# The fp32r front of an attention and gating block replaced by a plain fp32 one, with small filling matmuls

## Chip, cores and metric

One Trainium2 chip, eight NeuronCores, one launch. The work is split by batch: 16 batches, two per core, and no core talks to another. The metric is device time in microseconds of the slowest core.

## What is computed

Two blocks in a row on x of shape (16, 256, 256), both with a residual. The first is attention over a second sequence:

```python
query = seq2 + b_self
key   = concat([seq1 + b_prev, seq2 + b_self])
value = concat([seq1, seq2])
q, k, v = query @ Wq + bq, key @ Wk + bk, value @ Wv + bv      # 16 heads of 16
score_prev = q . k[:l1] * SCALE, masked by seq_len1            # all keys of seq1
score_self = (q * k[l1:]).sum(-1) * SCALE                      # only the query's own key of seq2
attn = softmax([score_prev, score_self]) . [v[:l1], v of itself]
x = x + attn @ Wo + bo
```

The second gates x by a sigmoid of x and of its exponential moving average, modulates it for 16 time constants, runs 16 moving averages, blends them, gates again, projects and normalises. The inputs are scaled so that scores need more than bf16's precision.

## The kernel before, in words

Each core does its two batches (b = 0, 1). Every engine has a program of its own, written out by hand in one order, and semaphores join them. Eight PSUM banks (m, s, o, x, two of each) are given out by the list `uses`: a name's bank is free when the semaphore count of its previous user has come.

The front: SP loads columns of small vectors, the weights wq, wk, wv and the inputs x2t and xt (transposed, 128 partitions by two blocks of 256). TensorE runs `WARM` = 7 filling matmuls, `bias_q`, `WARM_LATER` = 5 more, then the projections. Each projection is a `split_product`: both operands are cut into a top part (low bits masked off by VectorE, copied to fp32r by ScalarE) and a rest (VectorE or POOL), and three fp32r matmuls (top by rest, rest by top, top by top) stand for one. Since x and x2 are taken without the vectors b_prev and b_self, two `bias_product`s work out what these add. The order on TensorE is q0, k0, q1, k1, ks0 (keys of the second sequence), vs0, vp0, the self scores of batch 0, ks1, vs1, and then the maxima.

Scores need precision, so q and k are cut into three bf16 parts each (high, mid, low: `q_parts`, `k_parts`, `lower_q`, `lower_k`), and DMAs stack six pairs of parts with mask and maximum rows into `q_stack` and `k_stack` (`stack_parts`, on SP, k's high part of batch 0 on POOL). `max_scores(b, h)` forms a head's scores with queries on the partitions, VectorE takes the row maxima (`maximum`, L941), `top_parts` cuts them in parts, TensorE turns them (`top_rows`), ScalarE copies them out (`top_copy`), and SP puts them into q_stack (`stack_max`). `scores(b, h)` then forms the scores with keys on the partitions and the maximum already taken off, ScalarE exponentiates (`weights`, L753), and `values(b, g)` multiplies four heads at a time with the values (L479).

The order of TensorE from there: 16 maxima of batch 0, with vp1, self1 and top rows between them and a filling matmul after each other one; then maxima of batch 1 beside scores of batch 0; then scores of batch 1 with the output side of batch 0 between them (`between`); then the second block for both batches. Before the last output projection six filling matmuls (`FILLING`) bridge VectorE's work.

Of the kernel before, what the change touches and what calls it, by code (L numbers as in the profile page):

```python
# [45 lines left out]
DVE_BIAS, DVE_EXP, DVE_BLEND, DVE_NEAR, DVE_DONE = 6, 11, 16, 22, 24  # L46
ACT_EXP = 7
POOL_VALUES, POOL_ROWS, POOL_FAR = 6, 8, 11

WARM, WARM_LATER = 7, 5  # L50
# [20 lines left out]
def build(nc, d, out):  # L71
    ctx = ExitStack()
    with ctx:
# [13 lines left out]
        counts = {"pe_max": H, "pe_top": 2, "pe_score": H, "pe_av": 4, "pe_on": 2, "pe_near": CH, "pe_far": 2, "pe_out": 2, "top_t_ready": 2, "probs_ready": H, "o_ready": 2, "max_ready": H, "top_chain": 12, "num_chain": 5, "mod_chain": 3, "near_prod": CH, "states_ready": 2, "norm_chain": 7, "near_added": CH - 1}  # L87
# [4 lines left out]
        def part_of(room, n):  # L92
# [5 lines left out]
        wq_parts, wk_parts, wv_parts = ([sb(f"w{n}_{part}", [P, NB, E], F32R) for part in ("top", "rest")]  # L98
                                        for n in "qkv")
# [11 lines left out]
        bias_q, bias_kp, bias_ks, bias_o = (sb(n, [P, NB]) for n in ("bias_q", "bias_kp", "bias_ks", "bias_o"))  # L111
# [23 lines left out]
        def col(name, n=0):  # L135
# [5 lines left out]
        x_parts, x2_parts = ([[sb(f"{n}_{part}{b}", [P, NB, T], F32R) for part in ("top", "rest")] for b in range(B)]  # L141
                             for n in ("x", "x2"))
# [29 lines left out]
        wq_bits, wk_bits, wv_bits = o_t[:, 0:NB, :], o_t[:, NB:2 * NB, :], temporal  # L172
# [16 lines left out]
        loaded_cols, loaded_wq, loaded_wk, loaded_wv, loaded_ident, loaded_mask, loaded_consts, loaded_rest, stack_consts = (  # L189
            sem(n) for n in ("loaded_cols", "loaded_wq", "loaded_wk", "loaded_wv", "loaded_ident", "loaded_mask", "loaded_consts",  # L190
                             "loaded_rest", "stack_consts"))
        x2_in, x_in, q_stacked, k_stacked, mask_stacked, max_stacked0, max_stacked1, stored = (
            pair(n) for n in ("x2_in", "x_in", "q_stacked", "k_stacked", "mask_stacked", "max_stacked_a",
# [5 lines left out]
        wq_cut, wk_cut, wv_cut, wq_copied, wk_copied, wv_copied, wq_rested, wk_rested, wv_rested = (  # L199
            sem(f"w{n}_{what}") for what in ("cut", "copied", "rested") for n in "qkv")  # L200
# [7 lines left out]
        x2_copied, x_copied = (pair(n) for n in ("x2_copied", "x_copied"))  # L208
        q_high, k_high, q_mid, k_mid = (sig(n) for n in ("q_high", "k_high", "q_mid", "k_mid"))
        q_ready, k_ready, v_ready, v_self_ready, self_score_ready, top_t_ready, self_p_ready, \  # L210
            probs_ready, o_ready, attn_t_ready, hid_ready, soma_ready, gate_g_ready, mod_th_ready, mod_n_th_ready, \
            mod_top_ready, gated_n_ready, gate_t_ready = (sig(n) for n in (
                "q_ready", "k_ready", "v_ready", "v_self_ready", "self_score_ready",
# [3 lines left out]
        x2_cut, x_cut, x2_rested, x_rested = (pair(n) for n in ("x2_cut", "x_cut", "x2_rested", "x_rested"))  # L217
# [16 lines left out]
        uses = [("bias_q", 0, o_bank[0], (set_up, 0, 4)), ("bias_k", 0, o_bank[1], (set_up, 0, DVE_BIAS)), ("q", 0, x_bank[0], (q_ready, 0, 1)),  # L234
                ("k", 0, x_bank[1], (k_ready, 0, 1)), ("ks", 0, s_bank[0], (self_prod_ready, 0, 1)),
                ("vs", 0, s_bank[1], (v_self_ready, 0, 1)), ("vp", 0, o_bank[1], (v_ready, 0, 1)),
                ("self", 0, o_bank[0], (self_score_ready, 0, 1)),
                ("q", 1, m_bank[0], (q_ready, 1, 1)), ("k", 1, m_bank[1], (k_ready, 1, 1))]
        uses += [(f"m{h}", 0, m_bank[h % 2], (max_ready, 0, h + 1)) for h in range(H)]
        uses += [("ks", 1, x_bank[0], (self_prod_ready, 1, 1)), ("vs", 1, x_bank[1], (v_self_ready, 1, 1)),  # L240
                 ("vp", 1, x_bank[0], (v_ready, 1, 1)), ("self", 1, x_bank[1], (self_score_ready, 1, 1)),
                 ("filling", 0, s_bank[1], (v_self_ready, 0, 1)), 
                 ("top0", 0, x_bank[0], (top_t_ready, 0, 1)), ("top1", 0, x_bank[1], (top_t_ready, 0, 2))]
        uses += [(f"a{h}", 0, s_bank[h % 2], (probs_ready, 0, h + 1)) for h in range(H)]
        uses += [(f"m{h}", 1, m_bank[h % 2], (max_ready, 1, h + 1)) for h in range(H)]
        uses += [("av0", 0, o_bank[0], (o_ready, 0, 1)), ("av1", 0, o_bank[1], (o_ready, 0, 2)),
                 ("top0", 1, x_bank[0], (top_t_ready, 1, 1)), ("top1", 1, x_bank[1], (top_t_ready, 1, 2)),
                 ("blend", 0, x_bank[0], (set_up, 0, DVE_NEAR)), ("bias_o", 0, x_bank[1], (set_up, 0, DVE_DONE))]
        uses += [(f"a{h}", 1, s_bank[h % 2], (probs_ready, 1, h + 1)) for h in range(H)]
        uses += [("av0", 1, o_bank[0], (o_ready, 1, 1)), ("av1", 1, o_bank[1], (o_ready, 1, 2))]  # L250
        for b, four in ((0, m_bank + x_bank), (1, s_bank + o_bank)):
# [32 lines left out]

        def over_blocks(row):
            return row[:, :].unsqueeze(1).to_broadcast([P, NB, E])
# [8 lines left out]

        def stack_parts(eng, b, part, stack, ready, done, side, parts=range(NPARTS)):

            for n in parts:
                wait(eng, ready[n], b, 1)
                for at, pairs in enumerate(PARTS):  # L300
                    if pairs[side] == n:
                        eng.dma_start(stack[b][at:MASK_ROW:len(PARTS), :, :], part[b][n]).then_inc(done[b], 16)

        @block.sync
        def _(sp_eng):
# [17 lines left out]
            def same_rows(stack, row, src, done):  # L323

                n = src.shape[0]
                sp_eng.dma_start(stack[row:row + n, :, :], src.unsqueeze(1).to_broadcast([n, H, T])).then_inc(done, 16)

            def other_rows(b):

                same_rows(q_stack[b], MASK_ROW, one_row[:, :], stack_consts)  # L330
                same_rows(k_stack[b], TOP_ROW, minus_rows[:, :], stack_consts)
                same_rows(k_stack[b], MASK_ROW, mask_rows[b:b + 1, :], mask_stacked[b])

            def stack_max(b, e):

                wait(sp_eng, top_t_ready, b, e + 1)
                dst = q_stack[b][TOP_ROW:TOP_ROW + NPARTS, :, :].rearrange("r (h e) t -> r h e t", e=NB)[:, :, e, :]
                sp_eng.dma_start(dst, top_t[b][:, e, :]).then_inc(max_stacked[e][b], 16)

            sp_eng.wait_ge(set_pool, POOL_ROWS)  # L340
            other_rows(0)
            other_rows(1)
            stack_parts(sp_eng, 0, q_part, q_stack, (q_high, q_mid, q_low), q_stacked, 0)
            stack_parts(sp_eng, 0, k_part, k_stack, (k_high, k_mid, k_low), k_stacked, 1, (1, 2))
            stack_parts(sp_eng, 1, q_part, q_stack, (q_high, q_mid, q_low), q_stacked, 0)
            stack_parts(sp_eng, 1, k_part, k_stack, (k_high, k_mid, k_low), k_stacked, 1)
            for name, dst in loads_rest:
                load(dst, name, loaded_rest)
            for b in range(B):
                for e in range(NB):  # L350
                    stack_max(b, e)
# [7 lines left out]
        def _(pe):  # L359
# [16 lines left out]
            def bias_product(name, w, first, n):  # L376

                for e in range(NB):
                    last = product(bank_of[name, 0][:, n * e:n * e + n], lambda k: w[:, k, blk(e)],
                                   lambda k: cols[:, first + k:first + k + NB * (n - 1) + 1:NB], range(NB))  # L380
                last.then_inc(set_pe, 1)

            def split_product(name, done, b, lhs, rhs):

                dst = bank(name, b)
                (lt, lr), (rt, rr) = lhs, rhs
                for n in range(NB):
                    for k in range(NB):
                        for i, (x, y) in enumerate(((lt, rr), (lr, rt), (lt, rt))):
                            last = mm(dst[:, E * n:E * n + E], x[:, k, blk(n)], y[:, k, :], start=(k == 0 and i == 0),  # L390
                                      stop=(k == NB - 1 and i == 2))
                last.then_inc(done.sem, 1)

            def projected(name, done, b, weights, rows):

                dst = bank(name, b)
                for e in range(NB):
                    last = product(dst[:, T * e:T * e + T], lambda k: weights[:, k, blk(e)], lambda k: rows[:, k, :],
                                   range(NB))
                last.then_inc(done.sem, 1)  # L400
# [12 lines left out]
            def q_of(b):  # L413
                pe.wait_ge(x2_copied[b], 1)
                pe.wait_ge(x2_rested[b], 1)
                split_product("q", pe_q, b, wq_parts, x2_parts[b])
# [53 lines left out]
            def values(b, g):  # L470

                wait(pe, probs_ready, b, 4 * g + 4)
                if g == 0:
                    wait(pe, v_ready, b, 1)
# [109 lines left out]
            for _ in range(WARM):  # L584
                keep_warm(o_bank[1])
# [839 lines left out]
```

## Time and profile before

| | |
|---|---|
| median of 3 runs | 125.66 us (125.26 to 125.66) |
| profiled execution | 125.37 us |
| its span, slowest core | 123.6 us (cores: 121.6 to 123.6) |
| TensorE matmul busy | 106.6 us, 86% |
| TensorE weight load busy | 76.9 us, 62% |
| VectorE busy | 82.8 us, 67% |
| ScalarE busy | 52.6 us, 43% |
| POOL busy | 40.1 us, 32% |

The span runs from the first to the last instruction on a core. Busy times of TensorE come from pipelined instructions, whose records overlap; distances between starts tell more than durations. In the profile's rows a line number can be a helper's: L372 is any fp32 product, L390 any split product, L411 a filling matmul, L446 the maximum's scores, L466 the scores, L479 the values, L488 the transposes of the sums.

### The profile page before, as it was taken

Reading aid. Unit: us, or ns where it says so; the run is one execution under the profiler, and the core shown is the slowest. Engines: PE = TensorE matmul, PEld = TensorE weight load, DVE = VectorE, ACT = ScalarE, POOL = GpSimd, SP = SyncE. Lnnn points to the kernel's source line nnn. Section 1 sums busy time; section 2 is a strip of 40 time slices with the busy share of each in tenths; the row PEclk is TensorE's granted clock in tenths of the full one; section 3 lists DMA queues with packets and bytes.
Section 4 is the critical chain, followed back from the end, with each engine's and each line's share of the span. In section 5 each row is a group of like instructions: output and inputs, shape, how many; then the busy total and the mean of one; then the engine's idle time right before and its main releaser. Section 6 shows DMA issues by size and latency. Waiting matters only on the chain.

```text
span 123.6 us, 1987 instructions; the slowest of 8 cores (121.6 to 123.6 us)
## 1 busy us (share of the span) xinstructions
PE 106.6 (86%) x701; PEld 76.9 (62%) x701; DVE 82.8 (67%) x186; ACT 52.6 (43%) x106; POOL 40.1 (32%) x57
## 2 busy tenths in 40 slices
PE   5899999996867979996899898797999999899830
PEld 1469999983622435452675465576779988798410
DVE  2389937519799897986685992156997266709671
ACT  4144686692651047784767541637311212020200
POOL 6427406000341003000039920008364828541120
PEclk9999999999995599999999999999999999999997
DMA  3894037877785000000000000000000000000202
GB/s 59 192 325 103 15 92 227 257 213 211 185 290 191 4 5 0 7 0 4 5 4 0 0 5 0 0 0 0 0 0 5 3 3 0 0 0 0 85 0 85
DMA packets 6905, 7.95 MB, mean 64 GB/s; under 512 B 1486, under 2 KB 4880, under 8 KB 6896
## 3 DMA queue, kind: packets, MB, share of 16 engines
q1 hardware_dynamic: 6688, 7.44, 21.1%
q0 software_dynamic: 208, 0.40, 1.2%
q8 instruction: 5, 0.08, 0.3%
q14 instruction: 4, 0.03, 0.1%
HBM read 4.03 MB, written 0.52 MB: 37 GB/s over the span
## 4 chain that ended last, share of the span: by engine, by line
PE 59%; DVE 15%; issue 10%; POOL 5%; DMA 3%; ACT 3%; POOLq 1%; DVEq 0%; SPq 0%; ACTq 0%
PE x_bank L390 8%; PE o_bank L479 7%; PE o_bank L372 6%; DVE row_max L941 6%; PE x_bank L372 6%; PE m_bank L446 5%; PE s_bank L466 5%; POOL qk_room L1325 4%; DMA soma_room<-in_wq 3%; PE m_bank L523 3%; PE m_bank L390 2%; PE s_bank L390 2%; PE o_bank L411 2%; DVE qf L1001 2%; PE m_bank L372 2%
## 5 line engine op out<-in xcount | busy, mean ns | idle before, releaser
L753 ACT ACTIVATE probs<-s_bank 128x512 f32<-128x512 f32 x32 | 18.4, 597 | 16.7 <-PE s_bank L466 16.4
L941 DVE TENSOR_REDUCE row_max<-m_bank 128x2 f32<-128x512 f32 x32 | 21.2, 688 | 6.2 <-PE m_bank L446 6.1
L446 PE MATMUL m_bank<-k_stack,q_stack 97*128 97x256 bf16 x64 | 14.1, 307 | 4.1 <-DVE row_max L941 3.5
L446 PEld LDWEIGHTS m_bank<-k_stack,q_stack 97*128 97x128 bf16 x64 | 4.7, 103 | 12.9 <-DVE row_max L941 10.6
L466 PE MATMUL s_bank<-q_stack,k_stack 100*128 100x256 bf16 x64 | 11.7, 274 | 0.9 <-ACT probs L753 0.7
L479 PE MATMUL o_bank<-probs,v_ones 128*32 128x256 f32 x128 | 8.6, 385 | 1.6 <-ACT probs L753 1.6
L1316 POOL TENSOR_TENSOR state_in<-far_in,mod_n 128x512 f32<-128x512 f32 (+1 forms) x4 | 4.6, 1168 | 12.0 <-DVE mod_n L1015 12.0
L466 PEld LDWEIGHTS s_bank<-q_stack,k_stack 100*128 100x128 bf16 x64 | 5.4, 99 | 4.6 <-ACT probs L753 2.9
L1325 POOL TENSOR_TENSOR qk_room<-qk_room 128x448 f32<-128x448 f32 (+2 forms) x6 | 5.9, 978 | 7.1 <-DVE qk_room L1044 7.0
L411 PE MATMUL o_bank<-warm 128*128 128x512 bf16 x18 | 6.9, 545 | 1.4 <-DVE warm L1104 1.4
L1325 POOL TENSOR_TENSOR qk_room<-qk_room,v_self 128x384 f32<-128x384 f32 (+3 forms) x8 | 5.9, 743 | 2.6 <-DVE v_self L1044 1.4
L479 PEld LDWEIGHTS o_bank<-probs,v_ones 128*32 128x32 f32 x128 | 3.3, 109 | 4.8 <-ACT probs L753 2.8
L411 PE MATMUL s_bank<-warm 128*128 128x512 bf16 x13 | 6.3, 485 | 0.0
L1334 POOL TENSOR_SCALAR soma_room<-blend,pow_col 128x256 f32<-128x256 f32 x2 | 1.1, 554 | 15.7 <-DVE blend L1176 15.7
L1306 POOL TENSOR_TENSOR self_pv<-v_self,self_p 128x512 f32<-128x512 f32 x2 | 2.5, 1242 | 9.4 <-issue 9.4
L1295 POOL TENSOR_TENSOR far_in<-consts,sp 128x768 f32<-128x768 f32 x1 | 1.5, 1491 | 12.0 <-DVE sp L1148 12.0
L411 PEld LDWEIGHTS o_bank<-warm 128*128 128x128 bf16 x18 | 2.2, 134 | 4.3 <-issue 2.2
L1001 DVE TENSOR_TENSOR_SCAN qf<-sp_u,x1t 128x256 f32<-128x256 f32 x4 | 4.7, 1210 | 0.0
L1329 POOL TENSOR_TENSOR rstd<-var_eps,minus_half 128x2 f32<-128x2 f32 x2 | 1.4, 706 | 8.7 <-DVE var_eps L1086 8.7
L1026 DVE SCALAR_TENSOR_TENSOR kf<-qf,x1t 128x512 f32<-128x512 f32 x2 | 1.6, 824 | 3.8 <-ACT qf L800 3.8
L703 ACT ACTIVATE x_top<-x_bits 128x512 fp32r<-128x512 f32 x4 | 2.5, 630 | 3.3 <-DVE x_bits L898 3.3
L975 DVE TENSOR_TENSOR den<-s_bank,self_p 128x16 f32<-128x16 f32 x2 | 0.3, 170 | 4.9 <-PE s_bank L488 4.9
(297 smaller groups left out, 282.0 us busy)
## 6 DMA issues: line engine op xcount, KB each, us to landing
q_stack<-qk_room SPq DMA_DIRECT2D x12, 128.0 KB, 2.9
k_stack<-qk_room SPq DMA_DIRECT2D x9, 128.0 KB, 2.4
x2t<-in_x2t SPq DMA_DIRECT2D x2, 256.0 KB, 5.5
xt<-in_xt SPq DMA_DIRECT2D x2, 256.0 KB, 6.1
wg<-in_wg SPq DMA_DIRECT2D x1, 512.0 KB
out<-result SPq DMA_DIRECT2D x2, 256.0 KB, 2.0
k_stack<-qk_room POOLq DMA_DIRECT2D x3, 128.0 KB, 3.3
soma_room<-in_wq SPq DMA_DIRECT2D x1, 256.0 KB, 3.9
```

The source lines that it names most:

```text
L372: ins = mm(dst, lhs(k), rhs(k), start=(k == (kbs[0] if first is None else first)), stop=(k == (kbs[-1] if last_of is None else last_of)))
L390: last = mm(dst[:, E * n:E * n + E], x[:, k, blk(n)], y[:, k, :], start=(k == 0 and i == 0), stop=(k == NB - 1 and i == 2))
L411: mm(dst[:, :], warm[:, 0:P], warm[:, :], start=True, stop=True)
L446: last = mm(dst[:, T * t:T * t + T], q_stack[b][rows, slot(h), blk(t)], k_stack[b][rows, slot(h), :], start=True, stop=True)
L466: last = mm(dst[:, T * k:T * k + T], k_stack[b][rows, slot(h), blk(k)], q_stack[b][rows, slot(h), :], start=True, stop=True)
L479: last = mm(dst[32 * j:32 * j + 32, T * (g % 2):T * (g % 2) + T], v_ones[b][:, k, h, :], probs[:, h % 8, k, :], start=(k == 0), stop=(k == ...
L523: last = mm(dst[:, T * e:T * e + T], wg[:, k, blk(e)], x1t[b][:, k, :] if k < NB else ctx_t[:, k - NB, :], start=(k == 0), stop=(k == 2 * ...
L753: fn(probs[:, h % 8, :, :], halves(bank_of[f"a{h}", b]), ACT.Exp).then_inc(probs_ready.sem, 1)
L941: v.reduce_max(row_max[b][:, :, h], halves(bank_of[f"m{h}", b]), AX.X).then_inc(max_ready.sem, 1)
L1001: last = v.tensor_tensor_scan(ctx_t[:, c, :], sp_u[:, 0:1].to_broadcast([P, T]), x1t[b][:, c, :], 0.0, ALU.mult, ALU.add)
L1316: last = g.tensor_tensor(state_in[:, lo:hi, :], far_in[:, lo:hi, :], mod_n[:, k, :].unsqueeze(1).to_broadcast([P, hi - lo, D]), ALU.mult)
L1325: g.tensor_tensor(rows, rows, near_p[n % len(near_p)][:, :, 0:CH - n], ALU.add).then_inc(near_added.sem, 1)
```

## The change

The split of the projections' operands goes, with its buffers, semaphores and bias products. VectorE adds b_self to x2 and b_prev to x (`shifted`) and TensorE multiplies in plain fp32 from the loaded weights. `SCALE` moves from q into the exponentials. High parts of q and k are taken by ScalarE straight from PSUM with the bias, block by block, and the residuals by VectorE from PSUM; for batch 1 the low parts are POOL's. Constant and mask rows of the stacks are issued by ScalarE and POOL, the tops by ScalarE after their copy. Five of the remaining loads are issued before the stacks of batch 1, four after the first tops have landed. The order on TensorE becomes q0, k0, ks0, vp0, q1, k1, self0, and then one loop of 32 + `LAG` steps: scores run 14 steps behind the maxima, products of batch 1 and vs0 stand in quarters between the maxima, and values are split in two halves. Scores 6 to 17 use three banks in place of two. Filling matmuls: 14 at the start, none between the maxima, six near the end, each of 32 rows and 32 columns in place of 128 and 128, over the same 512 columns.

```diff
-WARM, WARM_LATER = 7, 5
+LAG = 14
+THREE = range(6, 18)
+WARM = 14
...
             def keep_warm(dst):
 
-                mm(dst[:, :], warm[:, 0:P], warm[:, :], start=True, stop=True)
...
+                mm(dst[0:32, :], warm[0:32, 0:32], warm[0:32, :], start=True, stop=True)
+
+            def by_block(name, done, b, weights, rows, es):
+
+                for e in es:
+                    if b == 0:
+                        bank(f"{name}{e}", b)
+                    elif e == 0:
+                        bank(name, b)
+                    product(block_of(name, b, e), lambda k: weights[:, k, blk(e)], lambda k: rows[:, k, :], range(NB))\
+                        .then_inc(done.sem, 1)
+
+            def q_of(b, es=range(NB)):
+                pe.wait_ge(queries_ready[b], 1)
+                by_block("q", pe_q, b, wq, queries[b], es)
...
+            pe.wait_ge(set_dve, 1)
+            for _ in range(WARM):
+                keep_warm(o_bank[1])
+            pe.wait_ge(loaded_wq, 16)
+            q_of(0)
+            pe.wait_ge(loaded_wk, 16)
+            k_of(0)
+            ks_of(0)
+            pe.wait_ge(loaded_wv, 16)
+            vp_of(0)
+            q_of(1)
+            k_of(1)
+            pe.wait_ge(loaded_ident, 48)
+            self_of(0)
+
+            def quarters(first, product_of, b):
+                return {first + NB * n + k: (product_of, b, (n,), (k,)) for n in range(NB) for k in range(NB)}
+
+            after_max = {**quarters(0, ks_of, 1), **quarters(4, vs_of, 0), **quarters(8, vs_of, 1),
+                         **quarters(13, vp_of, 1)}
+            after_score = {5: [lambda: top_rows(0, 1)], 12: [lambda: top_rows(1, 0)],
+                           20: [lambda: top_rows(1, 1)], 21: [blend_rows], 22: [lambda: sums_natural(0)],
+                           23: [output_bias], 25: [lambda: attended(0)], 27: [lambda: attention_out(0)],
+                           29: [lambda: hidden(0)], 30: [lambda: input_gate(0)]}
+            for n in range(B * H + LAG):
+                if n >= LAG:
+                    s = n - LAG
+                    scores(s // H, s % H)
+                if n < B * H:
+                    max_scores(n // H, n % H)
+                    if n in after_max:
...
+                        product_of, b, ns, ks = after_max[n]
+                        product_of(b, ns, ks)
+                    if n == 9:
+                        top_rows(0, 0)
+                    if n == 12:
+                        self_of(1)
+                if n >= LAG:
+                    if s >= 5 and s % 4 in (1, 2):
+                        values((s // 4 - 1) // 4, (s // 4 - 1) % 4, s % 4 - 1)
...
+            shifted(queries, x2t, "b_self", x2_in, queries_ready, 0)
+            shifted(keys, xt, "b_prev", x_in, keys_ready, 0)
+            middle_q(0)
+            middle_k(0)
             lower_q(0)
-            middle_k(0)
             lower_k(0)
-            self_products(0)
-            lower_q(1)
-            middle_k(1)
...
+            shifted(queries, x2t, "b_self", x2_in, queries_ready, 1)
+            shifted(keys, xt, "b_prev", x_in, keys_ready, 1)
...
+            blend_maximum()
+            self_products(0)
+            middle_q(1)
+            blend_softmax()
+            for n in range(B * H):
+                maximum(n // H, n % H)
+                if n == 1:
+                    middle_k(1)
+                if n == 5:
                     self_products(1)
```

## Rows read from the trace of the kernel before

**Rows 1.** Spans and mean granted clock of the cores, the quickest and the slowest.

```profile
core 1: 121.6 us, clock 0.965
...
core 3: 123.6 us, clock 0.967
```

**Rows 2.** Chain of waits, core 3: start us, us, engine, tile, line, instructions.

```profile
5.21 1.84 PE o_bank L372 x8
...
9.21 2.56 PE x_bank L390 x12
11.77 1.50 PE o_bank L372 x8
...
19.05 2.82 PE s_bank L390 x24
...
23.27 0.79 PE o_bank L430 x8
...
26.99 0.25 PE m_bank L446 x2
...
51.48 1.00 PE o_bank L479 x16
...
60.38 1.09 PE m_bank L488 x8
...
79.09 1.09 PE s_bank L488 x8
...
107.24 1.80 PE o_bank L372 x8
```

**Rows 3.** Timeline of TensorE, core 3: start us, us, operation, tiles, shapes, count.

```profile
1.45 3.17 PE L411 MATMUL o_bank<-warm 128*128 128x512 bf16 x7 [1.45 <-DVE warm L1104]
...
16.05 0.40 PE L390 MATMUL m_bank<-x_top,wq_rest 128*128 128x256 f32 x1
...
16.52 0.28 PE L390 MATMUL m_bank<-x_top,wq_rest 128*128 128x256 f32 x1
...
43.84 0.38 PE L466 MATMUL s_bank<-q_stack,k_stack 100*128 100x256 bf16 x2
...
49.09 0.39 PE L446 MATMUL m_bank<-k_stack,q_stack 97*128 97x256 bf16 x2
...
52.41 0.39 PE L446 MATMUL m_bank<-k_stack,q_stack 97*128 97x256 bf16 x2
...
114.50 1.46 PE L411 MATMUL o_bank<-warm 128*128 128x512 bf16 x6
116.32 1.99 PE L372 MATMUL s_bank<-wout,mixed 128*128 128x256 f32 x8 [0.36 <-DVE mixed L1074]
```

**Rows 4.** Page, costliest groups: busy us, mean ns, idle before and releaser.

```profile
L753 ACT ACTIVATE probs<-s_bank 128x512 f32<-128x512 f32 x32 | 18.4, 597 | 16.7 <-PE s_bank L466 16.4
L941 DVE TENSOR_REDUCE row_max<-m_bank 128x2 f32<-128x512 f32 x32 | 21.2, 688 | 6.2 <-PE m_bank L446 6.1
```

**Rows 5.** Timeline of TensorE, core 7, the later fillings and a split matmul.

```profile
5.29 1.24 PE L411 MATMUL o_bank<-warm 128*128 128x512 bf16 x5
...
7.63 0.28 PE L390 MATMUL x_bank<-x_top,wq_rest 128*128 128x256 f32 x1
```

**Rows 6.** Busy us (instructions) of PE, PEld, DVE, ACT, POOL; granted clock, DMA share, GB/s.

```profile
35.00:40.00 5.00, 4.07 (x18) 1.45 (x19) 4.90 (x13) 1.29 (x5) 1.50 (x1) 0.68 0.72 240
40.00:45.00 5.00, 4.76 (x22) 2.09 (x19) 4.22 (x10) 0.69 (x2) 0.00 (x0) 0.64 0.02 6
```

**Rows 7.** Timeline of VectorE, core 3: the first cut of x2.

```profile
6.68 0.43 DVE L898 TENSOR_SCALAR x_bits<-x2t 128x512 int32<-128x512 int32 x1 [0.35 <-DMA x2t<-in_x2t]
```

**Rows 8.** Timeline of ScalarE, core 3: q out of PSUM with its bias.

```profile
13.12 0.82 ACT L708 ACTIVATE qf<-x_bank,bias_q 128x256 f32<-128x256 f32 x2
```

**Rows 9.** Timeline of SP's queue, core 3, and the page's DMA issues (us to landing).

```profile
22.56 3.75 SPq L302 DMA_DIRECT2D q_stack<-qk_room  x6
...
q_stack<-qk_room SPq DMA_DIRECT2D x12, 128.0 KB, 2.9
```

More of the change, by code:

```diff
@@ L140, in build @@
         xt, x2t = each("xt", [P, NB, T]), each("x2t", [P, NB, T])
-        x_parts, x2_parts = ([[sb(f"{n}_{part}{b}", [P, NB, T], F32R) for part in ("top", "rest")] for b in range(B)]
-                             for n in ("x", "x2"))
+        keys, queries = each("keys", [P, NB, T]), each("queries", [P, NB, T])
         x_bits, x2_bits = sb("x_bits", [P, NB, T]), sb("x2_bits", [P, NB, T])
@@ L239, in build @@
[L239 to L250, printed above, removed]
@@ L252, in build @@
+        for b, four in ((0, m_bank + x_bank[::-1]), (1, s_bank + o_bank)):
             later = [("on0", num_chain, 2), ("on1", num_chain, 4), ("at", attn_t_ready, 1), ("wo", x1_ready, 1),
@@ L374, in product, with part_of_product, projected, natural @@
                 return ins
[L376 to L400, printed above, removed]
+            def part_of_product(name, done, b, lhs, rhs, n, ks):
+                dst = bank(name, b) if n == 0 and 0 in ks else bank_of[name, b]
+                last = product(dst[:, E * n:E * n + E], lhs, rhs, ks, 0, NB - 1)
+                if n == NB - 1 and NB - 1 in ks:
+                    last.then_inc(done.sem, 1)
+            def projected(name, done, b, weights, rows, es=range(NB), ks=range(NB)):
+                for e in es:
+                    part_of_product(name, done, b, lambda k: weights[:, k, blk(e)], lambda k: rows[:, k, :], e, ks)
+            def natural(name, done, b, rows, weights, ts=range(NB), ks=range(NB)):
+                for t in ts:
+                    part_of_product(name, done, b, lambda k: rows[:, k, blk(t)], lambda k: weights[:, k, :], t, ks)
             def flipped(name, done, b, src):
@@ L646, in output_bias @@
                 last.then_inc(set_pe, 1)
-            values(0, 3)
-            between = {1: [lambda: top_rows(1, 1)], 2: [lambda: sums_natural(0)], 3: [blend_rows], 4: [output_bias],
-                       7: [lambda: attended(0)], 9: [lambda: attention_out(0)],
-                       12: [lambda: hidden(0)], 14: [lambda: input_gate(0)]}
-            for h in range(H):
-                scores(1, h)
-                if h >= 5 and h % 4 == 1:
-                    values(1, h // 4 - 1)
-                for stage in between.get(h, ()):
-                    stage()
@@ L660, in _ @@
+            for k in range(NB):
+                values(1, 3, k)
             sums_natural(1)
@@ L895, in at, with shifted, middle @@
                 assert done[0] == mark, (done[0], mark)
[L897 to L909 removed]
+            ALL = (slice(None),) * 3
+            def shifted(dst, whole, name, loaded, ready, b):
+                dve.wait_ge(loaded[b], 16)
+                for k in range(NB):
+                    last = v.tensor_scalar(dst[b][:, k, :], whole[b][:, k, :], col(name, k), None, ALU.add)
+                last.then_inc(ready[b], 1)
+            def middle(b, name, bias, part, res, high, res_made, mid):
                 if b:
                     wait(dve, mid, b - 1, 1)
[L912 removed]
+                for e in range(NB):
+                    wait(dve, high, b, e + 1 if b == 0 else NB)
+                    v.scalar_tensor_tensor(res[:, e, :], block_of(name, b, e), bias[:, e:e + 1], part[b][0][:, e, :],
+                                           ALU.add, ALU.subtract).then_inc(res_made.sem, 1)
             def lower(b, part, res, mid, low):
@@ L1293, in _, with lower @@
             pool.wait_ge(loaded_consts, 32)
-            pool.wait_ge(set_dve, DVE_BIAS + 2)
+            pool.wait_ge(set_dve, DVE_SOFT)
+            def lower(part, res, mid, low):
+                wait(pool, mid, 1, 1)
+                g.tensor_tensor(part[1][2], res[:, :, :], part[1][1], ALU.subtract).then_inc(low.sem, 1)
+            lower(q_part, q_res, q_mid, q_low)
             step(g.tensor_tensor(far_in[:, :, :], c_far_e, sp[:, 0:D].unsqueeze(1).to_broadcast([P, 6 * CH, D]),
```

402 lines of the change are left out of this document (156 added, 246 removed).

## Prediction

> **What bounds the kernel now.** I read the spans of the cores first, then the chain of waits from its start, then TensorE's timeline, and only then the other engines, where the chain leaves TensorE. The slowest core needs 123.6 us, the quickest 121.6 [rows 1]. The chain [rows 2] is nearly all TensorE. From 5.2 to 27.0 us it never leaves it: bias products, then projections, twelve or twenty-four instructions at a time. Then come the marks by which I make the sum: the first maximum matmul (m_bank, L446) at 27.0, the first score matmul (s_bank, L466) at 43.8 [rows 3], the transposes of batch 0's sums (L488) at 60.4 and of batch 1's at 79.1, and the end at 123.6. Between 27.0 and 43.8 the chain alternates with VectorE: 16 maxima take 16.8 us, though one costs VectorE only 0.69 us [rows 4] and TensorE about a quarter of a microsecond. From 43.8 on TensorE is the bound again.
>
> TensorE's clock belongs to the same picture. In the chain 12 split matmuls of 256 columns take 2.56 us early, 0.213 us each, and 24 of them take 2.82 us later, 0.118 each [rows 2]: first the 1.2 GHz level, then 2.4. On core 3 the low level lasted to 16 us: one split matmul is recorded with 0.40 us at 16.05 and with 0.28 at 16.52 [rows 3]. On core 7 the five later fillings went from 0.43 us each (as the first seven, 3.17 us in all [rows 3]) to 0.25, and its split matmuls show 0.28 from 7.6 us on [rows 5]. So it is the front of the slowest core that pays most for the low level. In 40 to 45 us the granted clock is 0.64 [rows 6], low again for part of the stretch, while VectorE set the pace and fillings stood between the maxima.
>
> **The change part by part, front.** Removed: cutting every operand into two fp32r parts (VectorE, ScalarE, POOL), three matmuls per product, and the two bias products, 1.84 + 1.50 us in the chain [rows 2]. In their place VectorE adds the bias vectors to x and x2, and plain fp32 matmuls read the weights as loaded. Four fp32 matmuls of 256 columns (a whole projection) take 1.80 us in the chain [rows 2]; the split projection takes 2.82 / 2 = 1.41. Each projection so costs 0.3 to 0.4 more at the high level. I take 1.75. At the low level no row shows an fp32 projection; doubling, as 0.118 to 0.213 nearly does, gives 3.4 as one end and 1.75 the other.
>
> Start of the work: 14 fillings from 1.45 [rows 3] are over by 7.4 at 0.43 each, earlier if the clock rises under them. x2 is there at 6.7 us [rows 7], on some cores 0.8 later; two additions take about 0.5, a 512-column cut being 0.43 [rows 7]. First projection at 7.6. In TensorE's order stand q0, k0, ks0, vp0, q1, k1 and the self sums (0.79 [rows 2]) ahead of the first maximum: 7.6 + 6 x 1.75 + 0.8 = 18.9. The other chain that must be ready is the stack of parts. k0's second block ends at 11.2. ScalarE has then q's two high blocks, q's middle part and k's two high blocks, 0.4 each [rows 8] and 0.6 for a part (as an exponential of that size [rows 4]), so k is high at 11.9; VectorE's residual 12.4, ScalarE's middle copy 13.0; SP issues k middle, q low, k low, four DMAs at 0.62 each [rows 9], to 15.5, and the last lands 2.9 later [rows 9]: 18.4. TensorE is the later one. x and x2 of batch 1 are shifted on VectorE behind both lower parts, at about 14.3, when TensorE comes to q1 at 14.7: nothing lost, but only 0.4 to spare. First maximum at 19.2 with 0.3 for slips, against 27.0: 7.8 less.
>
> **Maximum stage.** Batch 1's ks, vs and vp and batch 0's vs now stand as single fp32 matmuls (0.43 each) between the maxima; the fillings there go. TensorE per step: 0.23 + 0.43 = 0.66; VectorE 0.61 (0.69 less overlap). The first score comes after 14 maxima, not 16 (LAG). VectorE: softmax of the blend and the residual of q1 before the first maximum, to 20.2; 14 x 0.61 = 8.5; a wait for k1's high part and its residual, 1.5; self_products(1) 0.85; top_parts 1.2: 32.2, and the score goes about a step ahead. I take 12.0 us for this stage, so 31.2, 4.8 less than the 16.8 of before. Were each maximum to cost as much as now, 14 x 16.8 / 16 = 14.7; that is the other end. Queued behind k1's wait is VectorE's third maximum, and for that TensorE waits; it is counted in the 1.5.
>
> **Maxima and scores together.** Eighteen steps instead of 15, then four scores up to batch 0's transposes. Four steps of both, with one group of values, take 52.41 - 49.09 = 3.32 us, 0.83 each; the group alone takes 1.00 in one piece [rows 2, 3], and the changed kernel splits it in two and gives the scores a third bank in the middle. The bare TensorE work is 0.23 + 0.23 + 0.25 = 0.71. I take 0.77 x 18 = 13.9, three matmuls of vp at 0.43 = 1.3, the transposes of the tops 0.4, and four scores with their values 2.9: 18.5, against 16.5 of before. 2.0 more; at 0.83 it would be 3.1 more, at 0.71 0.9. ScalarE takes over the four DMAs of the tops, some 0.7 each; it has 18 exponentials of 0.60 [rows 4], 10.8 in all, and about 3 of other work, and stays under 15.
>
> **To the second transposes.** 18.7 us before (79.1 - 60.4). Four scores (0.9) and one group of values (1.0) have moved ahead of it. The chain through blend, attention output and hidden rows is left as it is. 16.5, 2.2 less. Its cover is the POOL's near weights; these start a step earlier than before.
>
> **Tail.** 44.5 us with the same instructions; the six small fillings still last about 0.21 each, as the large ones do there [rows 3]. Nothing either way.
>
> **The sum.** -7.8 - 4.8 + 2.0 - 2.2 = -12.8: span 110.8. Outside the span lie 125.37 - 123.6 = 1.8, and the median of the runs is 0.3 above the profiled one: 112.9, called 113.0.
>
> **The rule weighed at the fillings.** The rows show that being recorded busy isn't enough: eight one-column matmuls (1.84 us busy in [rows 2]) stand before the first projection, and that still ran at 1.2 GHz, on core 3 like the next. Whether a filling of 32 rows and 32 columns, 512 streamed, counts as the 128 by 128 one does, no row shows. The Trainium skill, "TensorE: Matmul & The Clock Gate", section on the clock gate, says that the throttle is released by how busy the array has been and that transpose mode doesn't count in the same way; busyness would make the small fillings as good as large ones (113.0), and a measure of active cells would not (next paragraph). By that rule the forecast stands; no run so far tests it.
>
> **Rivals.**
> (a) The small fillings don't raise the clock. Then the front begins at 1.2 GHz at 7.6 and is dense. Core 3 shows what that costs: its dense work began at 9.2 and it was slow to 16. Taking 4 to 7 us of low clock, TensorE does 2 to 3.5 us less of work: 2.8, so 115.8; and if the gap of the six tail fillings (114.50 to 116.32 [rows 3]) lets the clock fall, up to 1.7 more, 117.5. For it: 1/16 of the array. Against it: the stream of columns is the same.
> (b) The interleaving doesn't pay: 14.7 in the maximum stage and 0.83 per step, 2.7 + 1.1 more than forecast, 116.8. For it: VectorE's order is strict, and k1's parts may come later than I think. Against: the vacant TensorE time in 27 to 43 us.
> (c) Slower than before. The clock stays low through the front and the maxima, since TensorE waits for VectorE in every step and no large filling is left. At 1.2 GHz a step costs 0.45 + 0.86 = 1.3 us on TensorE against VectorE's 0.61, so TensorE would lose a microsecond for every two at the low level. It takes 25 us of low clock to eat the 12.8; from there on the kernel is slower, and 35 us of it give 113.0 + 17.5 = 130.5. The longest low stretch after the front in the trace is the one inside [rows 6], below 8 us. For it: fillings missing. Against: fp32 matmuls are long and fill two thirds of each step.
> (d) The change doesn't shorten the front: the parts' DMAs queue behind the rest of the loads, and the first maximum comes at 24 rather than 19.2: 117.8.
>
> **How the numbers follow.** Forecast 0.50; (a) 0.27; (b) 0.13; (d) 0.06; (c) 0.04. The forecast's own bounds are +-2.5 (0.71 or 0.83 a step, 3.3 less or 1.5 more elsewhere). The range has to reach (a) and (b): 109.8 to 118.0. Faster by over 0.5%: all but (c), 0.95; within 0.5% (about what a measurement of this kernel can tell from no change) 0.01; slower 0.04.
>
> **What would show it.** Right: first maximum at 19 to 20 us on every core, no fp32 projection above 2 us in the front, first score near 31, the L488 transposes near 50 and 66, tail 44.5. Wrong for the fillings: projections of 3.4 us after 7.6 us, first maximum at 21 to 23. Wrong for (b): idle TensorE in front of m_bank released by row_max as now, and steps of 0.83 or more. A granted clock of 0.5 in the maximum stage would speak for (c). What would make the prediction wrong as a whole is a tail that isn't 44.5, since I carry it over unexamined.

## The result, and the profile after

The changed kernel took 131.44 us, median of 3 runs (131.31 to 131.47), against 125.66 before: 1.0466 times as long, with a 95% interval of 1.0418 to 1.0514. Ratios, here and below, leave out executions in which one die ran over 1% longer than the other or the whole over 1.5% longer than the fastest, so a ratio can differ a little from the quotient of two medians. The forecast was 113.0. The profiled execution took 131.44 us too, with a span of 129.6 on its slowest core.

The page of the changed kernel, parts 1, 2 and 5:

```profile
span 129.6 us, 1829 instructions; the slowest of 8 cores (126.9 to 129.6 us)
...
PE 117.6 (91%) x634; PEld 81.3 (63%) x634; DVE 74.5 (57%) x178; ACT 48.6 (38%) x99; POOL 41.7 (32%) x63
...
PEclk9999988888888888888888875888888888888887
...
L929 DVE TENSOR_REDUCE row_max<-m_bank 128x2 f32<-128x512 f32 x32 | 21.3, 689 | 5.9 <-PE m_bank L450 5.5
L740 ACT ACTIVATE probs<-s_bank 128x512 f32<-128x512 f32 x28 | 16.2, 597 | 14.2 <-PE s_bank L470 13.4
```

The row of the clock is the one to read. From the sixth slice (some 16 us) to the end the granted clock never returns to full. An exponential (L740, 597 ns) and a maximum (L929, 689 ns) cost what they did [rows 4]; it is TensorE that has become slower. The cores, the quickest and the slowest:

```profile
core 0: 126.9 us, clock 0.837
core 1: 129.6 us, clock 0.828
```

The mean clock was 0.965 to 0.967 in [rows 1], and it is 0.825 to 0.838 on all eight cores now. Windows of core 1 (busy us of PE, PEld, DVE, ACT, POOL with counts; granted clock, DMA share, GB/s) show that this is one fixed value:

```profile
10.00:15.00 5.00, 5.00 (x19) 4.14 (x18) 2.10 (x5) 2.28 (x6) 0.43 (x2) 1.00 0.76 131
15.00:20.00 5.00, 5.00 (x23) 4.33 (x22) 3.46 (x10) 3.06 (x9) 1.94 (x5) 0.91 0.84 244
20.00:25.00 5.00, 5.00 (x29) 4.12 (x28) 3.55 (x10) 2.32 (x7) 1.76 (x2) 0.81 0.69 210
...
120.00:125.00 5.00, 4.40 (x16) 2.19 (x14) 2.54 (x6) 0.84 (x2) 0.01 (x1) 0.81 0.14 52
```

It is 0.81 from 17.6 us on this core (16.7 to 20.9 on the others) until TensorE's last work, but for one fall to 0.50 from 77 to 81 us. The two cores of a pair fell within about 0.2 us of each other: cores 2 and 3 at 16.9 and 16.7, cores 4 and 5 at 20.7 and 20.9. Below, "the level" means this 0.81. It is neither 1.2 nor 2.4 GHz, and no stretch of the kernel before stays at it. TensorE's timeline on core 1, with the places that answer to [rows 3]:

```profile
1.44 6.15 PE L398 MATMUL o_bank<-warm 32*32 32x512 bf16 x14 [1.44 <-DVE warm L1095]
7.52 3.78 PE L368 MATMUL x_bank<-queries,soma_room 128*128 128x256 f32 x8
...
13.64 1.89 PE L368 MATMUL o_bank<-queries,mixed 128*128 128x256 f32 x8
...
19.09 2.27 PE L368 MATMUL s_bank<-keys,mixed 128*128 128x256 f32 x8
...
22.16 0.42 PE L450 MATMUL m_bank<-k_stack,q_stack 97*128 97x256 bf16 x2
...
35.50 0.44 PE L470 MATMUL s_bank<-q_stack,k_stack 100*128 100x256 bf16 x2
...
58.91 1.28 PE L493 MATMUL m_bank<-ident,o_t 128*128 128x128 f32 x8
...
77.47 1.92 PE L493 MATMUL s_bank<-ident,o_t 128*128 128x128 f32 x8 [0.72 <-ACT o_t L746]
...
122.01 2.39 PE L368 MATMUL s_bank<-wout,mixed 128*128 128x256 f32 x8
```

The profile records a plain fp32 matmul as two, so the four of a projection stand as x8. Three speeds of such a projection stand here: 3.78 us (q0, 1.2 GHz), 1.89 (ks0, 2.4 GHz), 2.27 (k1, at the level, 1.20 times 1.89). The column of the granted clock reads 1.00 in the first windows whatever the pace, here as in the kernel before, so the low level at the start has to be read from durations. The chain is TensorE as in [rows 2], only stretched; a step of eight such records that took 1.80 there takes 2.10 to 2.12 in the second block now:

```profile
7.59 3.71 PE x_bank L368 x8
...
58.98 1.21 PE m_bank L493 x8
...
107.47 2.12 PE s_bank L368 x8
```

### The profile page after: what moved, and what is told of

Read it like the earlier page. It is cut to its first block, busy times and chain, and to the rows that moved or that the text cites. A ratio compares the mean times of both kernels' runs of the same rounds, so it can differ in the third digit from the quotient of the medians.

```text
span 129.6 us, 1829 instructions; the slowest of 8 cores (126.9 to 129.6 us)
## 1 busy us (share of the span) xinstructions
PE 117.6 (91%) x634; PEld 81.3 (63%) x634; DVE 74.5 (57%) x178; ACT 48.6 (38%) x99; POOL 41.7 (32%) x63
## 4 chain that ended last, share of the span: by engine, by line
PE 76%; DVE 8%; issue 6%; ACT 4%; DMA 2%; POOLq 1%; POOL 1%; DVEq 0%
PE x_bank L368 12%; PE o_bank L483 8%; PE s_bank L368 8%; PE o_bank L368 7%; PE s_bank L470 5%; PE o_bank L398 5%; PE m_bank L450 4%; PE m_bank L368 4%; PE m_bank L528 3%; PE o_bank L528 3%; DVE row_max L929 3%; DMA q_stack<-top_t 2%; PE s_bank L570 2%; PE m_bank L570 2%; PE s_bank L493 1%
## 5 line engine op out<-in xcount | busy, mean ns | idle before, releaser
L929 DVE TENSOR_REDUCE row_max<-m_bank 128x2 f32<-128x512 f32 x32 | 21.3, 689 | 5.9 <-PE m_bank L450 5.5
L740 ACT ACTIVATE probs<-s_bank 128x512 f32<-128x512 f32 x28 | 16.2, 597 | 14.2 <-PE s_bank L470 13.4
L483 PE MATMUL o_bank<-probs,v_ones 128*32 128x256 f32 x128 | 11.6, 444 | 0.7 <-ACT probs L740 0.7
L1279 POOL TENSOR_TENSOR state_in<-far_in,mod_n 128x512 f32<-128x512 f32 (+1 forms) x4 | 4.6, 1164 | 17.2 <-DVE mod_n L1001 17.2
L450 PEld LDWEIGHTS m_bank<-k_stack,q_stack 97*128 97x128 bf16 x64 | 6.5, 109 | 5.6 <-DVE row_max L929 3.0
L398 PE MATMUL o_bank<-warm 32*32 32x512 bf16 x20 | 7.9, 568 | 1.4 <-DVE warm L1095 1.4
L1297 POOL TENSOR_SCALAR soma_room<-blend,pow_col 128x256 f32<-128x256 f32 x2 | 0.9, 476 | 18.6 <-DVE blend L1137 18.6
L398 PEld LDWEIGHTS o_bank<-warm 32*32 32x32 bf16 x20 | 2.4, 128 | 5.8 <-issue 4.4
L483 PEld LDWEIGHTS o_bank<-probs,v_ones 128*32 128x32 f32 x128 | 2.8, 113 | 4.8 <-issue 2.8
L368 PE MATMUL x_bank<-gate_room,x2t 128*128 128x256 f32 x16 | 5.6, 438 | 0.0
L368 PE MATMUL s_bank<-keys,mixed 128*128 128x256 f32 x16 | 5.0, 467 | 0.0
L368 PE MATMUL o_bank<-queries,mixed 128*128 128x256 f32 x16 | 4.7, 409 | 0.0
L368 PEld LDWEIGHTS s_bank<-keys,mixed 128*128 128x128 f32 x16 | 4.0, 252 | 0.9
```

The costliest lines, as they stand in the source:

```text
L368: ins = mm(dst, lhs(k), rhs(k), start=(k == (kbs[0] if first is None else first)), stop=(k == (kbs[-1] if last_of is None else last_of)))
L398: mm(dst[0:32, :], warm[0:32, 0:32], warm[0:32, :], start=True, stop=True)
L450: last = mm(dst[:, T * t:T * t + T], q_stack[b][rows, slot(h), blk(t)], k_stack[b][rows, slot(h), :], start=True, stop=True)
L483: last = mm(dst[32 * j:32 * j + 32, T * (g % 2):T * (g % 2) + T], v_ones[b][:, k, h, :], probs[:, h % 8, k, :], start=(k == 0), stop=(k == ...
L740: fn(probs[:, h % 8, :, :], halves(bank_of[f"a{h}", b]), ACT.Exp, scale=SCALE).then_inc(probs_ready.sem, 1)
L929: v.reduce_max(row_max[b][:, :, h], halves(bank_of[f"m{h}", b]), AX.X).then_inc(max_ready.sem, 1)
```

## The experiments

Every comparison is with the kernel before on the same chip. The runs were made on several chips, and the text says which have control runs of the changed kernel beside them. Within one execution the level is granted to some pairs of cores and not to others; a single pair is enough to set the time of the slowest core, so spans of cores are compared as well as medians.

**The filling matmuls' size.** Edit, and its reverse in the kernel before:

```diff
-                mm(dst[0:32, :], warm[0:32, 0:32], warm[0:32, :], start=True, stop=True)
+                mm(dst[:, :], warm[:, 0:P], warm[:, :], start=True, stop=True)
```

Without the fillings at the start:

```diff
-WARM = 14
+WARM = 0
```

> The changed kernel with its 14 + 6 filling matmuls back at 128 rows and 128 columns, nothing else. Theory A (the small fillings don't raise the clock; separately, the 13/16 level from 17 to 21 us on is set off by the dense fp32 work, whatever the fillings): the fillings get quicker under way, the first projection is at 2.4 GHz on most cores, first maximum near 19 instead of 21 to 22, the mean granted clock stays near 0.83, and the time is about 2.5 us below the changed kernel's 131.4, near 129. Theory B (the lower level of the granted clock comes from the small fillings, for instance from the sudden step to dense work after them): granted clock above 0.95, time near my forecast of 113.

> The changed kernel without the 14 fillings ahead of the front. Theory A: they did nothing, so the front starts as soon as x2 is there (about 6.8 rather than 7.5 us), still at 1.2 GHz, the clock rises between 10 and 13 us, and the time is 0 to 1 us below 131.4. If small fillings count at least for something, the rise comes later than in the changed kernel and the time is 1 to 3 us more.

> The kernel before with its fillings at 32 rows and 32 columns, nothing else. Theory A: no 0.81 level (mean granted clock above 0.9), the front of every core at 1.2 GHz until the split projections themselves have raised it (13 to 16 us), and more of the maximum stage at 0.5: 126.5 to 129. Theory B: the 0.81 level appears here too and the time is above 135.

Two of four executions of the large fillings took 117.22 and 119.14 us, the others 128.62 and 130.42, with cores 2 and 3 at the level. Without fillings at the start it was 117.51 (0.9369, 0.9312 to 0.9426; two executions only), with no core at the level. Neither theory had allowed for executions of one program that differ so. The changed kernel itself wasn't run on this chip, so this set can't say what the fillings have to do with the level. TensorE's timeline with large fillings, core 0:

```profile
1.45 5.30 PE L398 MATMUL o_bank<-warm 128*128 128x512 bf16 x14 [1.45 <-DVE warm L1095]
7.14 1.96 PE L368 MATMUL x_bank<-queries,soma_room 128*128 128x256 f32 x8 [0.39 <-DVE queries L888]
...
21.27 0.38 PE L450 MATMUL m_bank<-k_stack,q_stack 97*128 97x256 bf16 x2 [2.39 <-DMA k_stack<-qk_room]
```

Large fillings speed up and hand a projection of 1.96 us the high level; small ones take 0.43 us each to the last and hand over 3.78, as no fillings do (3.75 on six of the eight cores). Yet the first maximum hardly gains: it comes at 20.4 to 21.3 us on six cores, and at 22.7 and 23.3 on two, against 20.8 to 22.2 with small fillings. On core 0 TensorE now waits 2.39 us for the stack. The DMA issues of the same core from 5 to 25 us (median us to landing last):

```profile
q_stack<-qk_room SPq DMA_DIRECT2D x12, 128.0 KB, 5.4
k_stack<-qk_room SPq DMA_DIRECT2D x7, 128.0 KB, 4.9
```

They landed after 5.4 and 4.9 us, not after the 2.9 of [rows 9].

The kernel before with small fillings took 131.93 us (1.0498, 1.0439 to 1.0557). Windows of core 0:

```profile
35.00:40.00 5.00, 5.00 (x20) 2.56 (x19) 4.20 (x9) 2.62 (x7) 2.73 (x2) 0.50 0.82 212
40.00:45.00 5.00, 5.00 (x17) 1.15 (x16) 3.97 (x12) 0.37 (x1) 0.26 (x1) 0.50 0.27 103
```

TensorE is recorded busy for 5.00 of 5.00 us with small fillings between the maxima, and the clock stands at 0.50 until after 50 us, some 20 us in all on every core. That is more than was expected, and so is the time (131.93 against 126.5 to 129). There was no 0.81. This is rival (c)'s mechanism, though in the old kernel; in the new one fp32 quarters stand between the maxima and nothing fell to 0.50 there.

**Is the level made by the fillings?** On a second chip, with the changed kernel itself as control. The last run also leaves out the six fillings near the end (`FILLING` 6 to 0).

> The changed kernel itself, unaltered, beside the other runs of this set on one chip. If the 13/16 level belongs to this kernel (Theory B, its small fillings together with its fp32 front), the mean granted clock is 0.83 on most cores in most executions and the time near 131. If the level belongs to the executions or the chip that the first measurement fell on (Theory C), most executions have a mean clock above 0.97 and take 116 to 118, as the kernel without front fillings did (117.5).

> The changed kernel without the 14 front fillings again, more executions. Theory B: none of them shows a core near 0.83, 117 to 118. Theory C: it meets the level as often as the changed kernel does beside it.

> The changed kernel with fillings of 128 rows and 128 columns again. In two of its first four executions one pair of cores had 0.83. Theory B: less often at the level than the changed kernel beside it. Theory C: as often.

> The changed kernel without any filling, neither at the start nor near the end. If small fillings do nothing for the clock near the end either, the last projection starts as before and this is within 0.5% of the kernel without front fillings (117.5). If they hold the clock up there, the last projection meets 1.2 GHz on some cores and it is up to 1.7 us slower.

The control took 131.22 us, no fillings at the start 130.57 (1.0409, 1.0361 to 1.0458), large ones 130.97 (1.0418, 1.0371 to 1.0466), none at all 131.58 (1.0474, 1.0417 to 1.0532). All met the level. In eight executions of the control one to four of the pairs 0-1, 2-3, 4-5, 6-7 had it, never one core of a pair alone. Its profiled execution, by cores:

```profile
core 0: 128.8 us, clock 0.832
...
core 3: 127.4 us, clock 0.836
core 4: 115.1 us, clock 0.999
...
core 6: 115.4 us, clock 1.000
```

The same program in the same execution: 13.7 us between cores 0 and 4. In the two of the eight executions that left core 0 free, it took 114.6 and 115.6 itself. With large fillings the level came earlier, at 11.9 to 12.3 us on every core. Its windows, core 2:

```profile
10.00:15.00 5.00, 5.00 (x22) 4.31 (x21) 3.45 (x9) 2.83 (x6) 2.32 (x5) 0.89 1.14 169
15.00:20.00 5.00, 5.00 (x24) 4.32 (x23) 2.81 (x11) 1.98 (x6) 0.00 (x0) 0.81 1.10 243
```

So fillings don't make the level, and at 128 by 128 they bring it forward. Whether they do so by their own load, or only because the projections then run at 2.4 GHz from 7 us on, was not separated. The six late ones do nothing: without them the last projection on core 6, which stayed free, still ran at 2.4 GHz, though TensorE had stood still before it:

```profile
107.10 1.97 PE L368 MATMUL s_bank<-wout,mixed 128*128 128x256 f32 x8 [1.70 <-issue]
```

With them it took 1.99 (core 4 of the control).

**Number of instructions or switching of the array?** `queries` and `keys` become zero: this leaves out the moving operands of q, k and ks for both batches (vp and vs keep theirs) and keeps every instruction.

```diff
-                    last = v.tensor_scalar(dst[b][:, k, :], whole[b][:, k, :], col(name, k), None, ALU.add)
+                    last = v.tensor_scalar(dst[b][:, k, :], whole[b][:, k, :], 0.0, None, ALU.mult)
```

> The changed kernel again, as the control for the other runs of this set. On the chips of the first measurement and of the second set most executions had pairs of cores near 0.83 from 17 to 21 us on and took 131; on the chip of the first set its relatives had none or one pair. Here: 131 if this chip is of the first sort, 117.5 if of the second.

> The changed kernel with queries and keys set to zero (the addition of the bias vector is replaced by a multiplication with 0, same instruction and shape), so q0, k0, ks0, q1 and k1 multiply zeros, with the same instructions and times. If the 13/16 level answers to the electrical load of the multiplications, it comes later or not at all (116 to 118, or 122 to 128 if it comes in the maximum stage); if it answers to instructions issued, it comes at 17 to 21 us and the time is 131.

Again on the second chip. Control 131.04 us; with zeros 117.33 (0.9343, 0.9287 to 0.94), no core below 0.986. The window in which the level arrives, core 0, zeros:

```profile
15.00:20.00 5.00, 5.00 (x25) 4.41 (x24) 3.56 (x11) 3.20 (x9) 2.08 (x5) 1.00 0.84 247
20.00:25.00 5.00, 4.42 (x29) 3.30 (x27) 4.00 (x12) 2.31 (x8) 2.30 (x2) 1.00 0.70 216
```

and in the first control on the second chip, core 0, where the level came only at 20.0 us, so that the work before it can be compared:

```profile
15.00:20.00 5.00, 5.00 (x25) 4.41 (x24) 3.51 (x11) 2.93 (x9) 1.67 (x4) 1.00 0.89 252
20.00:25.00 5.00, 4.63 (x27) 3.41 (x25) 4.10 (x12) 2.50 (x7) 2.61 (x2) 0.81 0.86 238
```

The same 25 matmuls and 24 weight loads in 15 to 20 us, and only the numbers in them differ. The control run beside the zeros had fallen already, at 17.3 us. So the level follows the data, and the occupation of the engine alone doesn't bring it. A limit on current would behave so; no run here measures current.

**Thinning the dense front.** Four one-column fp32 matmuls (eight records) after each of the six projections, and then after ks0, vp0 and q1 alone.

```diff
+            def thin():
+                for e in range(NB):
+                    product(m_bank[0][:, e:e + 1], lambda k: wq[:, k, blk(e)], lambda k: wq[:, k, 0:1], range(NB))
...
             ks_of(0)
+            thin()
             pe.wait_ge(loaded_wv, 16)
             vp_of(0)
+            thin()
             q_of(1)
+            thin()
```

> The changed kernel with eight recorded one-column matmuls (about 0.95 us at 2.4 GHz, no load worth the name) after each of the six projections ahead of the maxima. If the 13/16 level is set off by the density of the fp32 front, it now comes later or not at all: without it 114.9 + 6 = 120.5. If it is set off by any dense stretch, it comes in the maximum stage, after 28 us: 134 to 136.

> The changed kernel with eight one-column matmuls after each of six projections, as in e4, now beside the control. If density of the front sets off the level: no core near 0.83 and 124.5 as in the first set. If not: the level comes in the maximum stage, after 28 us, and the time is 136.

> The changed kernel with such pauses only after ks0, vp0 and q1, at the high clock. Without the level 117.5 + 2.9 = 120.4, which would beat both kernels; with it, from 20 us on, 133.

Six pauses: 124.54 us on the first chip (0.991, 0.988 to 0.9939) and 124.22 on the second (0.9895, 0.9865 to 0.9926). Three: 119.94 (0.9554, 0.9485 to 0.9623). No core met the level in any execution, on the second chip beside a control that met it in every one. Six pauses took some 4 us more than the 120.5 expected without the level, since the one behind q0 cost more than its length: on core 5 the clock stayed down, and k0 still took 3.76 us at 12.67. One-column matmuls didn't raise the clock there either. TensorE's timeline with three, core 3:

```profile
14.02 1.89 PE L368 MATMUL o_bank<-queries,mixed 128*128 128x256 f32 x8
15.74 0.95 PE L368 MATMUL m_bank<-soma_room 128*128 128x1 f32 x8
16.55 1.97 PE L368 MATMUL o_bank<-gate_room,xt 128*128 128x256 f32 x8
18.36 0.95 PE L368 MATMUL m_bank<-soma_room 128*128 128x1 f32 x8
...
24.41 0.38 PE L450 MATMUL m_bank<-k_stack,q_stack 97*128 97x256 bf16 x2
```

Each pause costs 0.8 us of front, and the whole kernel gains eleven against the control (131.04 less 119.94).

**Where the pause has to be.** On a third chip, with a control.

> The changed kernel as the control of this set: 131 and pairs of cores near 0.83 if the chip meets the level, 117.5 if it doesn't, and then the set tells nothing of the level.

> One pause of eight one-column matmuls, after vp0, in place of the three of e7. If the longest unbroken stretch at 2.4 GHz counts (in the changed kernel the level came 5 to 9 us after the clock rose), two stretches of about 5 and 4 us stay below it: no level, 118.4. If the load summed over the front counts, one pause takes 0.9 of some 10 us and the level comes on some pairs: 131 to 132.

> The three pauses with fillings of 128 rows and 128 columns. The front then runs at 2.4 GHz from its start, so first maximum near 22 instead of 24 us. If the large fillings count as load, the level comes before the first pause, near 12 us, and the time is 130; if not, 118 to 119.

> The three pauses without the 14 front fillings. Small fillings do nothing for the clock and nothing for the level: 119.5 to 120.5, within 0.5% of e7 (119.9).

Control 131.35 us (1.0467, 1.0393 to 1.0541); one pause after vp0 132.36 (1.0555, 1.0497 to 1.0613); three pauses with large fillings 134.3 (1.0596, 1.0509 to 1.0682, from its executions of 132.56 and 133.37); three pauses without fillings 119.85 (0.9559, 0.951 to 0.9608). TensorE's timeline with one pause, core 5:

```profile
15.22 1.89 PE L368 MATMUL o_bank<-gate_room,xt 128*128 128x256 f32 x8
16.95 1.06 PE L368 MATMUL m_bank<-soma_room 128*128 128x1 f32 x8
17.87 2.37 PE L368 MATMUL s_bank<-queries,soma_room 128*128 128x256 f32 x8
```

The pause itself is slow already (1.06 us for 0.95): the level arrived about as it began, at 17.0 to 17.6 on cores 4 to 7, and once there it stayed. With large fillings it came at 11.2 to 12.3, ahead of the first of the three pauses, and on the slowest core the mean of 15 to 20 us was even 0.58, since that core also waited for the load of wv. Pauses ahead of the fall prevented it here; one that came with it didn't undo it.

Fewer, earlier pauses were tried last, one after ks0 alone and two (ks0, vp0):

> One pause, after ks0 (near 15.7 us), in place of e8's after vp0. The clock rises at 11 to 13 us, so the first stretch at 2.4 GHz is 3 to 5 us; the second, vp0, q1 and k1, is 5.3 us. If the level answers to the longest stretch with some 5.5 us as the point that was met in the changed kernel, it stays away on most executions: 118.3. If it answers to the sum over the front: 131 to 132 again, with the level 1 us later than in e8.

> Two pauses, after ks0 and vp0; the last stretch is q1, k1, 3.5 us. If stretches count, no level: 119.1, a little better than e7's 119.9. If the sum counts, the level comes on some pairs in the maximum stage, 131 to 132.

One: 118.23 us (0.9429, 0.94 to 0.9458). Two: 119.01 (0.9493, 0.9459 to 0.9527). No core was at the level, but this was a fourth chip, and the changed kernel didn't run on it. Whether one pause is enough on a chip that grants the level is open.

## Why the prediction was wrong, point by point

The marks on three cores, in us from the span's start. Core 0 and core 4 are from one execution of the unchanged edit (the control on the second chip), so the two columns differ in the level and not in the program.

| | predicted | after, core 1 | core 0, at the level | core 4, free of it |
|---|---|---|---|---|
| to the first maximum | 19.2 | 22.2 | 21.3 | 21.2 |
| to the first score | 12.0 | 13.3 | 13.3 | 12.5 |
| to batch 0's transposes | 18.5 | 23.4 | 23.4 | 21.2 |
| to batch 1's transposes | 16.5 | 18.6 | 18.5 | 16.0 |
| to the end | 44.5 | 52.1 | 52.2 | 44.2 |
| span | 110.8 | 129.6 | 128.8 | 115.1 |

The marks of core 4, in TensorE's timeline:

```profile
21.23 0.38 PE L450 MATMUL m_bank<-k_stack,q_stack 97*128 97x256 bf16 x2
...
33.75 0.38 PE L470 MATMUL s_bank<-q_stack,k_stack 100*128 100x256 bf16 x2
...
38.81 0.39 PE L450 MATMUL m_bank<-k_stack,q_stack 97*128 97x256 bf16 x2 [0.95 <-DVE row_max L929]
...
42.48 0.39 PE L470 MATMUL x_bank<-q_stack,k_stack 100*128 100x256 bf16 x2 [0.96 <-DMA q_stack<-top_t]
...
50.91 0.39 PE L470 MATMUL s_bank<-q_stack,k_stack 100*128 100x256 bf16 x2
...
54.93 1.09 PE L493 MATMUL m_bank<-ident,o_t 128*128 128x128 f32 x8
...
70.90 1.09 PE L493 MATMUL s_bank<-ident,o_t 128*128 128x128 f32 x8 [0.72 <-ACT o_t L746]
```

**The step that failed** is the tail's "44.5 us with the same instructions", and the same assumption in every other term: that TensorE runs at 2.4 GHz once it is up. The level took 0.8 + 2.2 + 2.5 + 8.0 us of the four later stages, and 13.7 of the whole span. In the tail, nearly all TensorE, that is 52.2 / 44.2 = 1.18. The 5.8 us by which the change is slower than before are this loss less some 8 that the change does bring: 125.37 less the 117.3 that remain with the level away (117.33 with zeros; 115.5 on the slowest free core of the control, and 1.8 outside the span). The prediction said that an unexamined tail could make it wrong as a whole; it had seen no reason to doubt it: in the trace of before the granted clock stands at 1.00 or 0.50, with means between them in windows that hold both, as in [rows 6].

The Trainium skill, "TensorE: Matmul & The Clock Gate", Part 1, "Seeing it yourself", names a third state at 13/16 for the whole die, set by a peak-current limiter when three cores of the die run dense matmuls, and says that all-zero operands don't trip it. The 0.81 and the zeros agree. That the whole die goes there doesn't: in one execution of the control cores 0 and 1 had 0.834 and 0.838 while 2 and 3, on the same die, had 1.000. The prediction weighed another rule of that page and passed over this one, which was the rival that came true; applied as a factor to the tail of 44.5 it gives 54.8, an estimate from that page. Measured were 52.2, as not all of the tail is TensorE.

**What trips it.** Shown: that the level needs the data in the dense fp32 projections (zeros) and their standing unbroken (three pauses), and that it doesn't need the fillings (none at all). Only argued: that it is a limit on current, and that the split front of before escapes because its fp32r matmuls draw less. Unexplained too: why a free core isn't caught later by the second block's fp32 products, nearly as dense. The length of dense work that is let through wasn't measured; the one pause that came too late and the three in time bound it on one program only.

**Front, 19.2 predicted, 21.2 free of the level.** Rival (a) was right in its mechanism: the small fillings don't raise the clock. q0 took 3.78 us, k0 2.70. Its 2.8 us came as 2.0, and its second part, a low clock for the last projection, didn't come (1.99 us). But its counterpart was wrong as well: with large fillings the first maximum came at 21.27 on core 0, since the stacks landed late (5.4 us a DMA, not 2.9), which is rival (d)'s cause in small. The rule weighed in the prediction, busyness, doesn't hold for these fillings: TensorE was recorded busy throughout them.

**Maxima, 12.0 against 12.5.** The interleaving paid; rival (b)'s 14.7 didn't come.

**Maxima with scores, 18.5 against 21.2.** The step price held: from 33.75 to 50.91 are 17.2 us; less the two waits (1.9), vp (1.3) and the tops (0.4), 13.6 for 18 steps is 0.76 each. Missing from the sum were the waits, for VectorE behind the blend's and tops' work and for the tops' DMAs on ScalarE, and five scores, not four, stood before the transposes (4.0 us, not 2.9).

**To the second transposes, 16.5 against 16.0; tail, 44.5 against 44.2.** Right where the level is absent. There the changed kernel needs 115.1 of span, 4.3 over the forecast, and about 117.3 in all: within the stated range, but 1.5 above rival (a)'s 115.8, by what the stage of maxima with scores took more.

**Rival (c)** had the sign, with chance 0.04, but another place and value: it looked for 1.2 GHz in the maxima, where TensorE waits in every step; the clock fell to 0.81 in the front, where TensorE doesn't wait.

## What to carry to other kernels

A denser front on all eight cores can lower the clock for the rest of the kernel: read the granted clock after a change, not only the stage that was changed, and count a fall to 0.81 of everything bound by TensorE (here 1.18 times, 13.7 us) among the rivals. A few cheap matmuls of one column between the dense fp32 projections kept it away here, if they came before the fall; three of them make this kernel 119.9 us, 0.956 times the one before, and the filling matmuls can then be left out. Of the two sizes measured only the full-sized filling raised the clock, and it is worth having only where the time it gives isn't spent waiting for a DMA.

## What was not expected of the hardware

- A granted clock of 0.81 that stays to the end, on pairs of cores: 127.3 to 130.4 us beside 114.1 to 115.6 on the free ones (eight executions of the control, second chip). In every profile with the level both cores of a pair fell within 0.3 us of each other, and two pairs of one die up to 3 us apart.
- It seems to vary with the chip: without fillings at the start no core had it in two executions on the first chip of the experiments, and some pair in all six on the second; with large fillings it was two of four against seven of seven. The changed kernel itself met it in all 16 executions on the second and third chips.
- It follows the data: the same matmuls with zeros ran at 1.00.
- Fourteen matmuls of 32 rows and 32 columns, 6.15 us of recorded busy time, left the clock at 1.2 GHz on all eight cores (q0 behind them took 3.36 to 3.78 us); in the kernel before, some 20 us of maxima with such fillings between them stood at 0.50.
